# Signals of the input by batch in the first front, and two alternating sets of expert sums turned back one pair later

### What does this kernel compute?

```python
x = L0_attn_x                                   # (4, 1024, 128) float32
x = x + 0.5 * ffn(layernorm(x), gate_w, gate_b, expert_w, expert_b)
x = x + attn(layernorm(x), Wq_down, Wk_down, Wv_down, Wq_up_c, ..., Wc)
x = x + 0.5 * ffn(layernorm(x), gate_w, gate_b, expert_w, expert_b)

def ffn(x, gate_w, gate_b, expert_w, expert_b):  # E = 8 experts, TOP_K = 2
    gate = einsum('bsd,ed->bse', x, gate_w) + gate_b
    _, idx = top_k(gate, 2)
    counts = zeros(8).at[idx.reshape(-1)].add(1.0)      # over all tokens
    expert_out = relu(einsum('bsd,ehd->bseh', x, expert_w) + expert_b)
    return einsum('bseh,e->bsh', expert_out, counts) / idx.size

def attn(x, ...):                               # 16 heads of 8, latent 64 per head
    # q, k, v by two low-rank products each, rotary half of q and k,
    # causal softmax attention over 1024 tokens, product with Wc
```

### What does the change do?

Each batch of x has a semaphore of its own, and the gate weights are loaded first, with one too. VectorE computes the statistics of a pair, then normalizes the pair before it. The product of the v weights goes behind the first front, into another bank; GpSimd's fills of the attention's buffers wait for the expert counts. In both expert stages the loops over pairs are written out, the sums alternate between two sets of buffers, TensorE turns the sums of a pair back between the second and the third expert of the next pair, and VectorE adds them to x (with the statistics in the first layer) behind the fifth expert of that pair.

```diff
--- before.py
+++ after.py
@@ -208,7 +208,7 @@
         gate_ps = bank[4]
         exp_ps = [bank[0], bank[1], bank[2], bank[3]]
         v_ps = bank[0:2]
-        w_prod_ps = {"q": bank[7][:, 0:CH // 2], "k": bank[7][:, CH // 2:CH], "v": bank[0][:, 0:C]}
+        w_prod_ps = {"q": bank[7][:, 0:CH // 2], "k": bank[7][:, CH // 2:CH], "v": work[0][:, 0:C]}
 
         x_sb = sb("x_sb", [P, N_TILE, C])
         xnt_all = sb("xnt_all", [P, N_TOK])
@@ -238,6 +238,7 @@
         xn = [sb(f"xn{p}", [P, TPC, C]) for p in range(2)]
         xnt = [sb(f"xnt{p}", [P, CH]) for p in range(2)]
         acc = [sb(f"acc{p}", [P, CH]) for p in range(2)]
+        acc_of = [acc, [sb(f"acc_odd{p}", [P, CH]) for p in range(2)]]
         gates = sb("gates", [P, N_TILE, E])
         gate_tmp = sb("gate_tmp", [P, N_TILE, E])
         first = sb("first", [P, N_TILE, E])
@@ -274,7 +275,8 @@
         parts_by_group = parts_dram.rearrange("s c b (g f) t -> s c (b g) f t", g=G)
 
 
-        x_loaded = sem("x_loaded")
+        x_loaded = [sem(f"x_loaded{b}") for b in range(B)]
+        gate_loaded = sem("gate_loaded")
         w_loaded = sem("w_loaded")
         pool_zeroed = sem("pool_zeroed")
         consts = sem("consts")
@@ -350,10 +352,10 @@
 
         @block.sync
         def _(sp):
+            sp.dma_start(gw[:], gate_wt).then_inc(gate_loaded, 16)
             for b in range(B):
                 sp.dma_start(x_sb[:, b * KT:(b + 1) * KT, :],
-                             x[b * T:(b + 1) * T, :].rearrange("(t p) c -> p t c", p=P)).then_inc(x_loaded, 16)
-            sp.dma_start(gw[:], gate_wt).then_inc(w_loaded, 16)
+                             x[b * T:(b + 1) * T, :].rearrange("(t p) c -> p t c", p=P)).then_inc(x_loaded[b], 16)
             sp.dma_start(gb[:], gate_b.rearrange("(a e) -> a e", a=1).broadcast_to([P, E])).then_inc(w_loaded, 16)
             sp.dma_start(ew[:], exp_wt).then_inc(w_loaded, 16)
             sp.dma_start(eb[:], exp_bt).then_inc(w_loaded, 16)
@@ -541,6 +543,9 @@
             pool.wait_ge(consts, 10)
             with pool.Fori(0, PAIRS) as it:
                 inverse_deviations(0, it)
+
+
+            pool.wait_ge(cnt_ready[0], 1)
             for r in range(N_RING):
                 nc.gpsimd.memset(v_st[r][:], 0.0).then_inc(stack_init, 1)
             pool.wait_ge(stack_init, 3)
@@ -642,9 +647,9 @@
                     reached(act, rest_ready[s], n + 1)
                     nc.scalar.copy(parts[p][:, s, 1, :], rest[:, s, :]).then_inc(mid_ready, 1)
 
+            front(0)
             act.wait_ge(w_prod, 1)
             nc.scalar.copy(w_v[:], w_prod_ps["v"]).then_inc(w_ready, 1)
-            front(0)
             act.wait_ge(w_prod, 3)
             for n in "qk":
                 src = w_prod_ps[n].rearrange("p (g m r i d) -> p g m r i d", g=G, m=2, r=2, i=2)
@@ -737,12 +742,10 @@
                                                   ALU.subtract, ALU.mult)
                 ins.then_inc(xn_ready[f][p], 1)
 
-            def ffn_front(f):
-
-                with v.Fori(0, PAIRS) as it:
-                    for p in range(2):
-                        normalize(f, it, p)
-                add_gate_biases(f)
+            def normalize_pair(it):
+                v.wait_ge(means_ready[0], it + 1)
+                for p in range(2):
+                    normalize(0, it, p)
 
             def add_gate_biases(f):
                 for p in range(2):
@@ -784,24 +787,10 @@
 
             def experts(f):
 
-                with v.Fori(0, PAIRS) as it:
-                    for e in range(E):
-                        for p in range(2):
-                            i = 2 * (e % 2) + p
-                            v.wait_ge(exp_ready[f][i], it * (E // 2) + e // 2 + 1)
-                            if e == 0:
-                                reached(v, back_ready[f][p], it)
-                                nc.vector.tensor_scalar(acc[p][:], exp_ps[i][:], neg_b[:, 0:1], b_sum[:],
-                                                        ALU.max, ALU.add).then_inc(exp_used[f][i], 1)
-                            else:
-
-                                reached(v, exp_used[f][2 * ((e - 1) % 2) + p], it * (E // 2) + (e - 1) // 2 + 1)
-                                nc.vector.scalar_tensor_tensor(
-                                    out=acc[p][:], in0=exp_ps[i][:], scalar=neg_b[:, e:e + 1], in1=acc[p][:],
-                                    op0=ALU.max, op1=ALU.add).then_inc(exp_used[f][i], 1)
+                def add_back(it):
                     for p in range(2):
                         reached(v, back_ready[f][p], it + 1)
-                        tiles = x_sb[:, ds(it * 2 * TPC + p * TPC, TPC), :]
+                        tiles = x_sb[:, it * 2 * TPC + p * TPC:it * 2 * TPC + (p + 1) * TPC, :]
                         nc.vector.tensor_tensor(tiles, tiles, work[p][:].rearrange("p (t c) -> p t c", c=C),
                                                 ALU.add).then_inc(x_done[f][p], 1)
                     if f == 0:
@@ -809,19 +798,41 @@
                         apart(v, dve_passed)
                         statistics(1, it)
 
+                for it in range(PAIRS):
+                    for e in range(E):
+                        for p in range(2):
+                            i, total = 2 * (e % 2) + p, acc_of[it % 2][p]
+                            v.wait_ge(exp_ready[f][i], it * (E // 2) + e // 2 + 1)
+                            if e == 0:
+                                reached(v, back_ready[f][p], it - 1 if it else 0)
+                                nc.vector.tensor_scalar(total[:], exp_ps[i][:], neg_b[:, 0:1], b_sum[:],
+                                                        ALU.max, ALU.add).then_inc(exp_used[f][i], 1)
+                            else:
+
+                                reached(v, exp_used[f][2 * ((e - 1) % 2) + p], it * (E // 2) + (e - 1) // 2 + 1)
+                                nc.vector.scalar_tensor_tensor(
+                                    out=total[:], in0=exp_ps[i][:], scalar=neg_b[:, e:e + 1], in1=total[:],
+                                    op0=ALU.max, op1=ALU.add).then_inc(exp_used[f][i], 1)
+                        if e == 4 and it > 0:
+                            add_back(it - 1)
+                add_back(PAIRS - 1)
+
 
             nc.vector.memset(pmax[:], -BIG)
-            v.wait_ge(x_loaded, 16 * B)
-            with v.Fori(0, PAIRS) as it:
+
+            for it in range(PAIRS):
+                v.wait_ge(x_loaded[it], 16)
                 statistics(0, it)
-            v.wait_ge(w_loaded, 16 * 20)
+                if it > 0:
+                    normalize_pair(it - 1)
+            normalize_pair(PAIRS - 1)
+            v.wait_ge(w_loaded, 16 * 19)
             for n in "qk":
                 even, odd = up[n][:, 0, :, DHE:DH:2], up[n][:, 0, :, DHE + 1:DH:2]
                 nc.vector.tensor_scalar(up[n][:, 1, :, DHE:DH:2], odd, -1.0, None, ALU.mult).then_inc(rot_w, 1)
                 nc.vector.tensor_copy(up[n][:, 1, :, DHE + 1:DH:2], even).then_inc(rot_w, 1)
             v.wait_ge(consts, 10)
-            v.wait_ge(means_ready[0], PAIRS)
-            ffn_front(0)
+            add_gate_biases(0)
             expert_weights(0)
             experts(0)
 
@@ -999,22 +1010,30 @@
                 pe.wait_ge(ews_ready[f], 1)
                 for p in range(2):
                     reached(pe, xnt_saved[f][p], PAIRS)
-                with pe.Fori(0, PAIRS) as it:
+
+                def turn_back(it):
+
+                    for p in range(2):
+                        reached(pe, exp_used[f][2 + p], (it + 1) * (E // 2))
+                        reached(pe, x_done[f][p], it)
+                        for t in range(TPC):
+                            ins = nc.tensor.transpose(work[p][:, t * P:(t + 1) * P],
+                                                      acc_of[it % 2][p][:, t * P:(t + 1) * P], ident[:])
+                        ins.then_inc(back_ready[f][p], 1)
+
+                for it in range(PAIRS):
                     for e in range(E):
                         if e == 2:
                             pe.wait_ge(ews_ready[f], 2)
+                            if it > 0:
+                                turn_back(it - 1)
                         for p in range(2):
                             i = 2 * (e % 2) + p
                             reached(pe, exp_used[f][i], it * (E // 2) + e // 2)
-                            nc.tensor.matmul(exp_ps[i][:], ews[:, e, :], xnt_all[:, ds(it * 2 * CH + p * CH, CH)],
+                            nc.tensor.matmul(exp_ps[i][:], ews[:, e, :],
+                                             xnt_all[:, it * 2 * CH + p * CH:it * 2 * CH + (p + 1) * CH],
                                              start=True, stop=True).then_inc(exp_ready[f][i], 1)
-                    for p in range(2):
-                        reached(pe, exp_used[f][2 + p], it * (E // 2) + E // 2)
-                        reached(pe, x_done[f][p], it)
```

(14 more changed lines are left out.)

### Where does the old version spend its time?

How to read it: one execution, slowest core, us unless ns; L and a number is a source line. 1 busy time by engine, 2 the same in 40 slices (tenths; PEclk the granted TensorE clock), 3 DMA queues, 4 the chain that set the end, 5 groups by cost and what they waited for, 6 DMA issues and landing times.

```text
span 752.5 us, 15813 instructions
## 1 busy us (share of the span) xinstructions
PE 663.8 (88%) x4660; PEld 312.0 (41%) x4660; DVE 620.7 (82%) x1261; ACT 369.8 (49%) x722; POOL 152.8 (20%) x218
## 2 busy tenths in 40 slices
PE   0699996986999999999999999999999988766997
PEld 0694333543334333433333343343344324563443
DVE  3957989898989988989898898998989935457887
ACT  0220000454047777777777777777777775320000
POOL 3800001365002212221121222121122211200000
PEclk9999999898559999999999999999999998756999
DMA  9000000145110110110111011011111023200101
GB/s 286 4 1 0 0 0 0 43 147 172 59 44 13 42 50 24 35 51 33 20 49 45 24 35 51 32 25 46 42 24 39 10 66 114 65 0 0 29 28 56
DMA packets 34051, 33.93 MB, mean 45 GB/s; under 512 B 9952, under 2 KB 24544, under 8 KB 34016
## 3 DMA queue, kind: packets, MB, share of 16 engines
q1 hardware_dynamic: 34016, 33.50, 14.8%
HBM read 22.11 MB, written 10.75 MB: 44 GB/s over the span
## 4 chain that ended last, share of the span: by engine, by line
PE 61%; DVE 14%; SPq 7%; issue 6%; DMA 5%; ACT 4%; DVEq 1%; POOL 1%; ACTq 0%; POOLq 0%
PE bank L1114 16%; PE bank L1009 13%; PE bank L1095 12%; PE bank L1082 9%; SPq L396 5%; DVE pmax L889 5%; ACT prob L686 3%; DMA den<-y_sb 2%; PE bank L1078 2%; PE bank L979 2%; DVE stats L718 2%; SPq L416 1%; PE bank L971 1%; PE bank L1125 1%; DVE prob L838 1%
## 5 line engine op out<-in xcount | busy, mean ns | idle before, releaser
L889 DVE TENSOR_REDUCE pmax<-bank 128x1 f32<-128x512 f32 (+2 forms) x576 | 359.2, 680 | 31.7 <-PE bank L1082 28.7
L686 ACT ACTIVATE prob<-bank 128x512 f32<-128x512 f32 x576 | 309.7, 605 | 136.3 <-PE bank L1095 134.0
L1082 PE MATMUL bank<-stack_k,stack_q 48*128 48x128 bf16 (+2 forms) x1280 | 207.8, 274 | 7.2 <-DVE pmax L889 4.6
L1095 PE MATMUL bank<-stack_q,stack_k 50*128 50x512 bf16 (+3 forms) x768 | 188.3, 332 | 13.0 <-ACT prob L686 12.5
L1114 PE MATMUL bank<-prob,v_st 128*32 128x512 f32 (+3 forms) x1536 | 166.2, 505 | 0.5 <-POOL prob L592 0.5
L592 POOL TENSOR_SCALAR_AFFINE_SELECT prob<-prob 128x512 f32<-128x512 f32 x128 | 79.6, 641 | 370.6 <-ACT prob L686 370.6
L1009 PE MATMUL bank<-xnt_all,ews 128*128 x256 | 117.5, 617 | 6.2 <-DVE acc L794 4.2
L1095 PEld LDWEIGHTS bank<-stack_q,stack_k 50*128 50x128 bf16 x768 | 57.2, 95 | 157.9 <-ACT prob L686 134.3
L1082 PEld LDWEIGHTS bank<-stack_k,stack_q 48*128 48x128 bf16 x1280 | 89.9, 97 | 72.3 <-DVE pmax L889 54.7
L799 DVE SCALAR_TENSOR_TENSOR acc<-bank,neg_b,acc 128x512 f32<-128x512 f32 x112 | 82.6, 749 | 10.6 <-PE bank L1009 5.5
L1009 PEld LDWEIGHTS bank<-xnt_all,ews 128*128 128x128 f32 x256 | 49.5, 197 | 68.9 <-issue 59.3
(11 more groups left out here) (88 smaller groups left out, 379.7 us busy)
## 6 DMA issues: line engine op xcount, KB each, us to landing
parts_dram<-parts SPq DMA_DIRECT2D x16, 384.0 KB, 3.5
stack_q<-parts_dram SPq DMA_DIRECT2D x32, 96.0 KB
stack_k<-parts_dram SPq DMA_DIRECT2D x32, 96.0 KB
x_sb<-x SPq DMA_DIRECT2D x4, 512.0 KB, 5.9
stack_q<-parts_dram SPq DMA_DIRECT2D x32, 64.0 KB
stack_k<-parts_dram SPq DMA_DIRECT2D x32, 64.0 KB
y_dram<-y_sb SPq DMA_DIRECT2D x64, 32.0 KB
y_sb<-y_dram SPq DMA_DIRECT2D x8, 256.0 KB, 2.8
```

The source lines that it names most:

```text
L686: nc.scalar.activation(prob[:, s % N_PBUF, :], st_ps[s % N_RING][:], ACT.Exp, scale=SCALE).then_inc(exp_done, 1)
L889: ins = nc.vector.tensor_reduce(pmax[:, j, qt:pieces[-1][0] + 1:step, c:c + 1], work[w][:].rearrange("p (a t) -> p a t", t=tiles * P), AX. ...
L1082: ins = nc.tensor.matmul(work[w][:, col:col + tiles * P], stack_q[r][rows, j // 2, qt * P:(qt + 1) * P], stack_k[r][rows, j // 2, k0 * P:( ...
L1095: ins = nc.tensor.matmul(st_ps[s % N_RING][:, col:col + w], stack_k[r][rows, j // 2, kt * P:(kt + 1) * P], stack_q[r][rows, j // 2, q:q + ...
```

### What were the times without the change?

| what | us |
|---|---|
| time, median of 3 runs (749.22 to 814.72) | 752.19 |
| profiled execution, its own time | 754.23 |
| profiled execution, span of the trace | 752.5 |
| TensorE busy | 663.8 (88%) |
| VectorE busy | 620.7 (82%) |
| ScalarE busy | 369.8 (49%) |
| GpSimd busy | 152.8 (20%) |
| first statistics instruction starts | 10.40 |
| first expert product of the first layer starts | 57.19 |
| first normalizing for the attention starts | 130.07 |
| first expert product of the last layer starts | 683.95 |

### What did the forecast say?

The prediction took the time as the sum of three changed stretches: 8.5 - 4 - 0.5 + 1, given as 5 to 7 us gained from 752.19 us. Predicted 745.5 us, range 738.5 to 751.5.

### What happened to the run time?

Slower: a run takes 1.0% more time than it did.

The changed kernel takes 761.9 us (median of 19 runs, 757.53 to 881.1) against 755.75 us for the kernel before (19 runs, 749.22 to 814.72). The ratio is 1.0104, 95% interval 1.0073 to 1.0134: 1% slower; it leaves out the executions of a slower state, 881.1 and 814.72 among them. The 752.19 us from which the prediction started were the median of three runs.

The account below looks back on a forecast made before the run.

Parts of the forecast that it names:

- three stretches: First front, first expert stage and last expert stage: the only parts said to change, together 5 to 7 us gained.
- The chance of 0.88 for a change within 2%: Whole kernel: within 2% 0.88, faster by over 2% 0.09, slower 0.03.
- The front: Start to first expert product: a signal per batch ends gate products near 36 instead of 49; 8.5 us gained.
- The first expert stage: VectorE's absence behind the fifth expert makes TensorE wait 2.8 us per pair, period about 17.9; about 4 us lost.
- The fills beside the first expert pair: First expert stage: moved fills cost about 0.5 us; slowing the sums, with a slow x start, about 756 us.
- The last expert stage: Wait for the last sum before turning back goes, banks cover 1.4 us of additions; 1 us gained together.

### Why was the prediction wrong?

**The main cause.** The kernel became 1% slower because TensorE's loop over head groups, in which nothing was edited, came to lie elsewhere in memory. The edits ahead of it made TensorE's program some 230 instructions longer there. In its new place the loop fetched its code anew at each of its three jumps back. A jump took 3.3 to 3.8 us instead of 0.2, the three pauses came to 17.6 us, and stretches at half of TensorE's clock followed. Attention took 26.8 us more in the profiled execution (518.8 against 492.0 us), where the other stretches together gained 13. Shown by moving the loop alone: with 50 instructions that only wait for a semaphore already reached added ahead of all of TensorE's work, the changed kernel took 744.39 us against 753.11 for the kernel before (ratio 0.986, 0.979 to 0.993), its code fetches fell from 46 to 20, the pauses were gone and attention took 496.5 us. So 22.3 of the 26.8 us go with the pauses; the other 4.5 stay open. And the kernel before, moved by 128 instructions, got three pauses, 45 fetches instead of 18 and 771.64 us (ratio 1.024, 1.018 to 1.030), although its first expert product started within 0.1 us of where it had.

The Trainium skill, page "Runtime: NRT & Kernel Launch", section "Instruction fetch mechanics", says that an engine's code comes in 16 KiB blocks, that TensorE holds 128 KiB of it, and that a taken branch whose target is outside the current window of two pages stalls until the target's page has been fetched. The 16 KB packets and the pauses at the jumps back agree. By these figures TensorE would hold eight blocks (an estimate): a loop that touches seven leaves one for what is fetched ahead, and one that touches eight does not. The nine packets from one jump back to the next, eight and one ahead, fit this. So do the two kernels and the four moved ones: no pauses in the kernel before, moved by 256 instructions or not, nor in the changed kernel moved by 50; pauses in the changed kernel, moved by 150 or not, and in the kernel before moved by 128. But counted from the program's first instruction, the loop would touch eight pieces in both kernels; the count comes out only if the program itself begins some way behind a border, and no trace shows that or the contents of the memory. That the place decides is shown; seven against eight is an inference. The same section speaks of a window of two pages and of no instruction cache. Here the measurement differs: the loop of the kernel before, 6.66 pieces long, jumped back three times with no fetch between 313 and 567 us.

**The step that failed.** The prediction named three stretches, the first front and the two expert stages, and took the time as their sum: 5 to 7 us gained, 745.5 us, with attention left as it was. It was this step, that what isn't edited keeps its time: attention was put at nothing and took 26.8 us more. The terms as written add up to 5.0 us (8.5 - 4 - 0.5 + 1), where 745.5 us needs 6.7, and 3.6 us of the miss lie in the start: the kernel before has a median of 755.75 us over 19 runs, not 752.19. Without the pauses the kernel came to 744.39 us, near the forecast, but that is the time of another program, and partly luck: the three stretches gained 12.4 us in the changed kernel's trace, more than their sum, and attention still took 4.5 us more without the pauses. The chance of 0.88 for a change within 2% was right by the bound and of no help for the sign.

**The front: right in kind, too small.** Forecast were 8.5 us, measured 12.2. The gates ended at 33.57 us rather than at 36, and the first expert product followed 11.4 us later, as three weight products after the gates instead of two. The normalizing, no longer beside GpSimd's fills, went from 0.61 to 0.27 us an instruction. In the kernel before, the first four of these instructions, ahead of the fills, were 0.34 to 0.35 us long by their records (successive ones overlap), and those beside the fills 0.84 to 1.90. The Trainium skill, page "SBUF — State Buffer", section "SBUF: two separate sides", has GpSimd and VectorE's instructions of a mode with two ports share a pair of ports, which the one that starts first holds for its whole length; the trace agrees for this instruction, which reads and writes SBUF, but does not show its mode.

**The first expert stage: right in kind, too large.** It was forecast to lose 4 us, as VectorE leaves the sums just when it only keeps pace with TensorE, and TensorE fills its four banks and waits. It does: 2.11 us of wait where before it was 1.44. The forecast was 2.8 us a pair; the stage lost 2.2 us. Of these about 1.7 are the stretch of half clock behind the first of the waits: with it the period of a pair was 18.7 us, without it 17.0, against 17.1 before and 17.9 forecast.

**The fills beside the first expert pair: not seen.** They were charged with 0.5 us, and were the strongest way to a slower kernel. TensorE's first 40 records took 20.01 us in one unbroken stretch, as 32 took 16.04 before. VectorE's sums, which read PSUM, were not slowed; only one small instruction on SBUF was, 0.74 us instead of 0.17.

**The last expert stage: right in kind, too small.** Forecast was 1 us, measured 2.4. The records of a pair, 32 of them, and the turning back take 14.61 us without a wait; the period before was 15.4.

### What carries over to other kernels?

A loop that is long against an engine's code memory has a hidden state: where its first instruction lies. Any edit ahead of it on the same engine can change that, and then the edit is charged with time that isn't its own. Before judging such an edit, look at the code queue's packets and at pauses with the releaser "issue" at the loop's jump back, and move the loop by some tens of instructions, in idle time, to compare like with like. Where a sum is made of stretches, measure also those that the change doesn't touch.

### What was not expected of the hardware?

- A pause takes more than its own length, and how much more varies: TensorE's clock fell to half during the pause at 399 to 405 us and came back near 419 us. Against the same kernel without pauses, attention took 22.3 us more for 17.6 us of pauses (changed kernel), 8.8 for 7.4 (changed kernel, moved by 150 instructions) and 19.9 for 7.6 (kernel before, moved by 128), from one execution each.
- The length of the pause depends on the place as well: 5.7 to 6.0 us in the changed kernel, 2.2 to 2.7 us where the loop lay 150 instructions (changed kernel) or 128 instructions (kernel before) further on. The jump back itself takes 3.3 to 4.0 us in all three. In the long pauses a second packet of code starts before the first product (at 312.4, 402.2 and 490.8 us in the changed kernel); in the short ones it starts only behind it. That the loop's beginning lay across two pieces in the first case is likely, but wasn't tried.
- Instructions that do nothing are not free: 256 of them, two met waits each, took TensorE about 28 us, 0.11 us each, and held its first product 10.2 us back, though it had 20 us of idle time; 128 in the same place did not delay the first expert product.
- With the copy of the v weights moved behind the first front, ScalarE's table load (1.28 us), which before ran once at 5.40 us, stands in the loop of the front and ran four times, at 13.12, 18.08, 23.04 and 28.00 us; only the first held up TensorE, for 1.3 us.
